# Reordered operations at the seams of a four-stage transformer kernel: products by high parts, projections by token halves, last copies on ScalarE

## The diff under test

Four places are touched. In stage b the second token half of the first expert's up products runs all products with the high part of x first, and those with its low part behind them. At the start of stage c the projections go in the order keys half 0, queries half 0, keys half 1, queries half 1, with the turning of token half 1 behind the first projection; ScalarE and VectorE copy in that order, the two `keep_warm` products stand ahead of the first stacking, the first stacking waits for the third copy in place of the second, and the stackings of group 1 (`later`) come behind the second pair of scores in place of the first. At the end of stage c ScalarE copies the last sums in place of VectorE, and 1 in place of 3 `keep_warm` products stands ahead of the last turn. In the seam to stage d VectorE takes the statistics of each token half directly behind that half's division.

```diff
--- before.py
+++ after.py
@@ -327,6 +327,12 @@
             return 6 + e % 2
+        PROJECTIONS = ((1, 0), (0, 0), (1, 1), (0, 1))
+
+        def projection_bank(keys, h):
+
+            return 2 + 2 * (1 - keys) + h
+
         def turned_half(h):
             return ps[:, XT_BANK + h, 0:T // 2]
@@ -621,6 +627,19 @@
                 for f in quarters:
                     c = slice(f * P, f * P + P)
                     three(ps[:, bank + f, x], w_hi[:, c], w_lo[:, c], xth[:, x], xtl[:, x]).then_inc(done, 1)
+
+
+            def second_parts(k, bank, w_hi, w_lo, quarters, done):
+                x = columns(1)
+                pe.wait_ge(xh_ready[k], 2)
+                for f in quarters:
+                    c = slice(f * P, f * P + P)
+                    pe.matmul(ps[:, bank + f, x], w_hi[:, c], xth[:, x], start=True, stop=False)
+                    pe.matmul(ps[:, bank + f, x], w_lo[:, c], xth[:, x], start=False, stop=False)
+                pe.wait_ge(xl_ready[k], 2)
+                for f in quarters:
+                    c = slice(f * P, f * P + P)
+                    pe.matmul(ps[:, bank + f, x], w_hi[:, c], xtl[:, x], start=False, stop=True).then_inc(done, 1)
             def a_project(p, bank):
@@ -883,7 +902,7 @@
             first_half("b", 0, rounded("b", 0)[:, 0], rest_of("b", 0)[:, 0], range(NF))
             to_channels("b", (1,))
             keep_warm(4, 1)
-            second_half("b", 0, rounded("b", 0)[:, 0], rest_of("b", 0)[:, 0], range(NF), f_up["b"])
+            second_parts("b", 0, rounded("b", 0)[:, 0], rest_of("b", 0)[:, 0], range(NF), f_up["b"])
             pe.wait_ge(xt_ready["b"], 1)
             for t in range(NB):
                 last = pe.matmul(ps[:, LOGIT_BANK["b"], t * E0:t * E0 + E0], xt[:, t * P:t * P + P], r0w[:],
@@ -990,25 +1009,24 @@
                         last.then_inc(c_zt, 1)
             warm_seam("c", 5)
-            to_channels("c")
-            keep_warm(5, 1)
-
-            for bank, w in ((2, w1k), (4, w1q)):
-                for h in range(2):
-                    pe.wait_ge(xt_ready["c"], h + 1)
-                    pe.matmul(ps[:, bank + h, 0:T // 2], w[:], xt[:, columns(h)], start=True,
-                              stop=True).then_inc(c_qk_ps, 1)
+            to_channels("c", (0,))
+            for i, (keys, h) in enumerate(PROJECTIONS):
+                if i == 1:
+                    to_channels("c", (1,))
+                pe.wait_ge(xt_ready["c"], h + 1)
+                pe.matmul(ps[:, projection_bank(keys, h), 0:T // 2], (w1k if keys else w1q)[:], xt[:, columns(h)],
+                          start=True, stop=True).then_inc(c_qk_ps, 1)
+            keep_warm(7, 2)
             pe.wait_ge(const, CONST_SEL)
-            pe.wait_ge(c_hi, 2)
-            pe.wait_ge(c_lo, 2)
+            pe.wait_ge(c_hi, 3)
+            pe.wait_ge(c_lo, 3)
             c_stacked(0, 6, 1)
-            keep_warm(7, 2)
             pe.wait_ge(c_hi, 4)
             pe.wait_ge(c_lo, 4)
             c_stacked(0, 1, 0)
             keep_warm(7, 3)
-            later = {0: (0, 1), 2: (2,), 4: (3,), 5: (4,), 6: (5,)}
+            later = {1: (0, 1), 2: (2,), 4: (3,), 5: (4,), 6: (5,)}
             for m in range(STEPS + 2):
                 c_max_scores(m)
                 for u in later.get(m, ()):
@@ -1053,7 +1071,7 @@
                     c_back(q - (NQ * QUADS - 4))
             for g in range(4):
                 c_weighted_values(NQ * TILES - 4 + g)
-            keep_warm(5, 3)
+            keep_warm(5, 1)
             c_back(NQ - 1)
             keep_warm(5, 4)
@@ -1090,8 +1108,8 @@
         @block.scalar
         def _(act):
-            def to_channels(k):
-                for h in range(2):
+            def to_channels(k, halves=(0, 1)):
+                for h in halves:
                     act.wait_ge(xt_ps, 2 * "abcd".index(k) + h + 1)
                     if k in "abd":
                         act.activation((xtha if k == "a" else xth)[:, columns(h)], turned_half(h),
@@ -1197,11 +1215,13 @@
                     comb_rows("b")
             act.activation(spare[:], neghalf[:], ACT.Exp)
-            to_channels("c")
-            for i in range(4):
-                keys, h = 1 - i // 2, i % 2
+            to_channels("c", (0,))
+            for i, (keys, h) in enumerate(PROJECTIONS):
                 act.wait_ge(c_qk_ps, i + 1)
-                act.activation(chi[:, keys, columns(h)], ps[:, 2 + i, 0:T // 2], ACT.Copy).then_inc(c_hi, 1)
+                act.activation(chi[:, keys, columns(h)], ps[:, projection_bank(keys, h), 0:T // 2],
+                               ACT.Copy).then_inc(c_hi, 1)
+                if i == 0:
+                    to_channels("c", (1,))
             act.wait_ge(const, CONST_ALL)
             def c_keys(n, heads, bank):
@@ -1235,6 +1255,9 @@
                 act.activation(pt1[:, m % PRING, :], ps[:, SCORE_BANK["exp", m], :], ACT.Exp, scale=SC1).then_inc(c_exp, 1)
+            act.wait_ge(c_pv, NQ * TILES)
+            for h in range(2):
+                act.activation(zt[:, NQ - 1, columns(h)], ps[:, 7, columns(h)], ACT.Copy).then_inc(c_z, 1)
             act.activation(spare[:], neghalf[:], ACT.Gelu)
             to_channels("d")
             for f in range(2):
@@ -1310,11 +1333,11 @@
-                dve.wait_ge(centred, "abcd".index(k))
-                norm_stats(0, tile, ready, halves=(0,))
                 if k == "b":
+                    dve.wait_ge(centred, "abcd".index(k))
+                    norm_stats(0, tile, ready, halves=(0,))
                     last_weighted(k, 1)
-                norm_stats(0, tile, ready, halves=(1,))
+                    norm_stats(0, tile, ready, halves=(1,))
                 def stream(t):
                     return dst[k][:, t, :]
@@ -1606,10 +1629,9 @@
             norm_seam("b", "c", lambda t: ps[:, t, 0:C], f_back["b"])
-            for i in range(4):
-                keys, h = 1 - i // 2, i % 2
+            for i, (keys, h) in enumerate(PROJECTIONS):
                 dve.wait_ge(c_hi, i + 1)
-                dve.tensor_tensor(clo[:, keys, columns(h)], ps[:, 2 + i, 0:T // 2],
+                dve.tensor_tensor(clo[:, keys, columns(h)], ps[:, projection_bank(keys, h), 0:T // 2],
                                   chi[:, keys, columns(h)].bitcast(F32), ALU.subtract).then_inc(c_lo, 1)
             dve.wait_ge(const, CONST_ALL)
             dve.wait_ge(c_stack_ps, 1)
@@ -1668,12 +1690,11 @@
             for n in range(NQ - 1):
                 dve.wait_ge(c_zt, n + 1)
                 c_normalise(n, n, slice(0, NB)).then_inc(c_att, 1)
-            dve.wait_ge(c_pv, NQ * TILES)
-            for h in range(2):
-                dve.tensor_copy(zt[:, NQ - 1, columns(h)], ps[:, 7, columns(h)]).then_inc(c_z, 1)
+            dve.wait_ge(centred, "abcd".index("c"))
             for h, half in enumerate(HALVES):
                 dve.wait_ge(c_zt, NQ + h)
                 link(c_normalise(NQ - 1, h, half))
+                norm_stats(0, lambda t: att[:, t, :], halves=(h,))
             norm_seam("c", "d", lambda t: att[:, t, :])
```

## The program it belongs to

```python
def _layernorm(x):                      # no gain, no bias, eps 1e-5
    ...
def _L0_attn_ref(x, Wq, Wk, Wv, Wo):    # 16 query heads, 4 key/value heads of 64, rotary, causal
    ...
def _L0_ffn_ref(x, ...):                # shared expert + 8 experts of 512, top 2, tanh gelu
    ...
def _L1_attn_ref(x, w_Q, w_K, w_V):     # 16 heads of 8, no mask, no output projection
    q = (x @ w_Q).reshape(Bs, Ts, H, HD).transpose(0, 2, 1, 3)
    k = (x @ w_K).reshape(Bs, Ts, H, HD).transpose(0, 2, 1, 3)
    v = (x @ w_V).reshape(Bs, Ts, H, HD).transpose(0, 2, 1, 3)
    scores = jnp.einsum('bhtd,bhsd->bhts', q, k) / jnp.sqrt(jnp.asarray(HD, x.dtype))
    probs = jax.nn.softmax(scores, axis=-1)
    attn = jnp.einsum('bhts,bhsd->bhtd', probs, v)
    return attn.transpose(0, 2, 1, 3).reshape(Bs, Ts, H * HD)
def _L1_ffn_ref(x, ...):                # gelu router, 4 experts of 512, top 2, exact gelu
    ...
x = L0_attn_x                           # (8, 512, 128) float32
x = x + _layernorm(_L0_attn_ref(_layernorm(x), ...))     # stage a
x = x + _layernorm(_L0_ffn_ref(_layernorm(x), ...))      # stage b
x = x + _layernorm(_L1_attn_ref(_layernorm(x), ...))     # stage c
x = x + _layernorm(_L1_ffn_ref(_layernorm(x), ...))      # stage d
return x
```

## Baseline

| | before |
|---|---|
| median of 3 runs | 285.58 us (284.36 to 285.87) |
| the profiled execution | 284.32 us |
| span of its slowest core (4) | 282.5 us |
| PE busy | 265.3 us (94%) |
| DVE busy | 190.7 us (67%) |
| ACT busy | 182.7 us (65%) |
| POOL busy | 116.0 us (41%) |
| granted TensorE clock, mean by core | 0.989 to 0.997 |
| chain that ended last | PE 67%, ACT 12%, DVE 11%, issue 5% |

### One profiled run, no edit

One profiled execution on the slowest core, in us unless ns is written; L12 is line 12 of the kernel. 1 busy time (PEld: TensorE's weight loads), 2 busy tenths in 40 slices (PEclk: granted clock), 3 DMA queues, 4 the chain that ended last, 5 costly groups with the idle time before them and its releaser, 6 DMA issues.

```text
span 282.5 us, 4893 instructions; the slowest of 8 cores (281.0 to 282.5 us)
## 1 busy us (share of the span) xinstructions
PE 265.3 (94%) x1712; PEld 178.7 (63%) x1712; DVE 190.7 (67%) x433; ACT 182.7 (65%) x373; POOL 116.0 (41%) x104
## 2 busy tenths in 40 slices
PE   7897999999999897999999999999999999799992
PEld 2584777677777655888888854454555443398682
DVE  3674566665666575596867675989889633819866
ACT  2328767777677642998888706958666777189740
POOL 4689999999940013010009049980000000504001
PEclk9799999999999999999999999999999999999999
DMA  6647787900000470003620000000000000000001
GB/s 133 183 111 176 194 179 175 249 21 2 3 1 2 63 237 0 2 0 86 162 56 0 0 0 2 0 0 0 2 0 0 2 2 0 0 2 0 0 2 37
DMA packets 11486, 14.74 MB, mean 52 GB/s; under 512 B 2835, under 2 KB 5293, under 8 KB 11462
## 3 DMA queue, kind: packets, MB, share of 16 engines
q1 hardware_dynamic: 11238, 14.10, 20.0%
q10 hardware_dynamic: 192, 0.26, 0.4%
q0 software_dynamic: 32, 0.07, 0.2%
HBM read 11.52 MB, written 0.28 MB: 42 GB/s over the span
## 4 chain that ended last, share of the span: by engine, by line
PE 67%; ACT 12%; DVE 11%; issue 5%; POOL 2%; DMA 1%; ACTq 0%; DVEq 0%; POOLq 0%
PE ps L600 9%; PE ps L602 8%; PE ps L601 8%; PE ps L962 6%; PE ps L973 6%; PE ps L714 5%; ACT pb L1115 5%; PE ps L701 5%; PE ps L932 4%; PE ps L679 3%; ACT kst L1211 3%; ACT ptt L1125 3%; DVE st L1273 2%; DVE nm L1369 2%; POOL rstd L453 2%
## 5 line engine op out<-in xcount | busy, mean ns | idle before, releaser
L453 POOL TENSOR_TENSOR rstd<-mv,neghalf 128x2 f32<-128x2 f32 x16 | 11.4, 716 | 107.6 <-DVE mv L1282 107.2
L1115 ACT ACTIVATE pb<-ps,nm 128x256 f32<-128x256 f32 (+2 forms) x64 | 33.4, 528 | 19.5 <-DVE nm L1369 19.5
L1478 DVE TENSOR_TENSOR hidl<-hid,hidh 128x1024 fp32r<-128x1024 f32 x26 | 31.6, 1225 | 20.7 <-ACT hidh L1181 20.5
L1369 DVE TENSOR_REDUCE nm<-ps 128x2 f32<-128x512 f32 (+3 forms) x32 | 25.6, 822 | 27.9 <-PE ps L679 26.2
L1235 ACT ACTIVATE pt<-ps 128x512 f32<-128x512 f32 x64 | 34.1, 600 | 15.2 <-PE ps L962 14.3
L1624 DVE TENSOR_REDUCE nm<-ps 128x2 f32<-128x1024 f32 x32 | 38.2, 1222 | 4.3 <-PE ps L932 4.0
L588 PE MATMUL ps<-still 128*128 128x512 bf16 x86 | 26.5, 421 | 3.7 <-DVE mv L1282 1.9
L1181 ACT ACTIVATE hidh<-hid 128x1024 fp32r<-128x1024 f32 x26 | 27.6, 1061 | 0.8
L1125 ACT ACTIVATE ptt<-ps 128x384 f32<-128x384 f32 (+1 forms) x48 | 25.2, 529 | 3.1 <-PE ps L701 2.1
L1177 ACT ACTIVATE hid<-ps,f0b 128x512 f32<-128x512 f32 x36 | 23.1, 679 | 4.0 <-PE ps L602 3.9
L714 PE MATMUL ps<-ptt,v 128*64 128x128 f32 x320 | 22.8, 280 | 2.0 <-ACT ptt L1125 1.0
(11 more groups left out here) (257 smaller groups left out, 588.0 us busy)
## 6 DMA issues: line engine op xcount, KB each, us to landing
f0w<-f0w SPq DMA_DIRECT2D x12, 256.0 KB, 4.4
f1w<-f1w SPq DMA_DIRECT2D x8, 256.0 KB, 7.1
combb<-rows SPq DMA_DIRECT2D x8, 256.0 KB, 4.0
q<-oab SPq DMA_DIRECT2D x30, 64.0 KB, 3.1
f0w_late<-f0w SPq DMA_DIRECT2D x6, 256.0 KB, 6.2
wo<-wo SPq DMA_DIRECT2D x4, 128.0 KB, 5.0
k<-oab SPq DMA_DIRECT2D x6, 64.0 KB, 2.0
x<-x SPq DMA_DIRECT2D x2, 128.0 KB, 2.9
```

The costliest lines, as they stand in the source:

```text
L1115: act.activation(pb[:, n % 3, s, c], ps[:, s_bank(n, s), c], ACT.Exp, bias=nm[:, n % 4, k:k + 1], accum_out=sums[:, n % 8, k:k + 1]).then_ ...
L1478: dve.tensor_tensor(hidl[:, e % 2, two, :], hid[:, e % 2, two, :], hidh[:, e % 2, two, :].bitcast(F32), ALU.subtract).then_inc(f_lo[k], 1)
```

## Forecast, written ahead of the run

TensorE is busy nearly throughout, but at the places touched the end hangs on ScalarE or VectorE. Terms 0 + 0.6 - 0.15 = +0.45 us, less a doubt, gave 285.9 us, range 284.5 to 287.0.

## Timing with the edit

Change in run time: +0.4%.

The changed kernel takes 285.77 us (median of 20 runs) where the kernel before, on the same chip, takes 284.81 us (20 runs). The ratio is 1.004, with a 95% interval of 1.0029 to 1.005: 0.8 to 1.4 us slower; it is taken over the executions with an undisturbed clock alone (18 and 19 of the 20), the two medians over all. The profiled execution's slowest core spans 284.2 us (282.5 us before).

A forecast was written before the change was run, and what follows sets the result against it.

The forecast's parts named there:

- Start of stage c: Start of stage c: stacking behind the second pair of scores starts ScalarE's sixteen copies later, on the chain; +0.6 us.
- a doubt: Start of stage c: earlier queries might win back part of the loss; about 0.1 us taken off the sum.
- Stage b: Stage b: high parts first start TensorE about 0.5 us earlier, but ScalarE's gelus can't follow; worth 0.
- End of stage c: End of stage c: ScalarE copies, two warming products fewer (about 0.1 us) and statistics by halves; together -0.15 us.
- two gains: End of stage c: fewer warming products give about 0.1 us, statistics by halves an earlier first power; together -0.15 us.

## Looking back

### Why the time was in the predicted range, and which term was mis-sized

The changed kernel is 0.4% slower (ratio 1.0029 to 1.005, about 1.1 us). The main cause is one line of the diff: the stackings of head group 1 were moved behind the second pair of scores. With that line alone put into the kernel before, the start of ScalarE's run of copies in stage c moved 0.71 us later and the kernel took 1.0028 (1.0013 to 1.0042) of its time; with that line alone taken back from the changed kernel, 0.70 us of the 0.82 us at this place came back. The second cause is a reciprocal of VectorE that starts 0.49 us later behind the last turn; it came with the changed end of stage c alone, put into the kernel before.

The prediction was 285.9 us, with +0.45 us as the sum of its terms, and the measured time, 285.77 us, is in its range. That it came within 0.13 us is luck. It was added to a time of the kernel before of 285.58 us, the median of three runs, where twenty runs give 284.81 us. This start was 0.8 us too high, and the change itself 0.7 us too small: about +1.1 us was measured, more than twice the forecast sum. The direction was right, but one term of the sum was too small, one had the wrong sign, and stage b wasn't free.

- Start of stage c, forecast +0.6 us, measured +0.82 us. The mechanism held: the run of sixteen copies on ScalarE is the chain there, it is released by the stacking, and the stacking waited behind two pairs of scores. ScalarE's idle time ahead of the run grew from 0.84 to 1.55 us, and the delay went through undiminished: the copy of the values, the first exponential and the last sums all stayed at the same distance from the run, within 0.01 us. VectorE's maxima came earlier for nothing, as was said. Two things were missing from the size. The line alone cost 0.71 us and not 0.6: the second pair of scores started 0.14 us after the end of the key copy that it needs, where the forecast had 0.08 us, and the working's 0.64 us had been rounded down. The other 0.12 us is of the new order of the projections, for which the forecast had even taken about 0.1 us off as a doubt. The last key half was copied third and not second, so the first stacking started later, and ScalarE, which takes the first key copy, the query copy and the next key copy in a row, became what the first pair of scores waits for. This reason is read from the trace; the 0.12 us is in all four kernels that have the new order and in none of the others, but the order was not run by itself.
- Stage b, forecast 0, measured +0.1 us. TensorE's earlier start was eaten by its wait for the gelu (0.83 us ahead of the weight load in place of 0.15 us), as forecast. The small loss seems to be in the order: the first quarter's sum is now complete only after eight products with the high part of x, and the first gelu waited 0.24 us for it. This too was not run by itself; the 0.1 us is in the four kernels that have the new order and in none of the others.
- End of stage c, forecast -0.15 us, measured +0.27 us. This step failed. Its two gains were there: 0.11 us from the copy to the turn and 0.11 us on the statistics by halves. Of the first, 0.07 us is TensorE taking up the turn sooner after the copy, with two warming products fewer, and 0.04 us is a shorter copy. It took for granted that the reciprocal starts as soon as the turn is done. It started 0.41 us after its wait was met.

What that 0.41 us is: with VectorE's wait for the centring (GpSimd's shift of the stream, done 69 us earlier) put directly ahead of the last division, its wait for the turn became a separate instruction of VectorE, and VectorE stood idle there for 4.2 us. What the runs show is a delay that comes and goes with the place of an instruction-fetch packet. In the three kernels with the late reciprocal (0.90 to 0.91 us behind the turn) the packet came 0.6 to 1.0 us after the reciprocal's start, on all cores. With eight small instructions more ahead of the same two waits the 0.91 us fell to 0.54 us, and the packet came 15 us ahead of the reciprocal. In the kernel before, where no separate wait stood ahead of the first reciprocal, it came 15 us ahead as well, and the reciprocal followed the turn by 0.42 us. With the wait for the centring moved ahead of the earlier divisions it came 8 us ahead, and the reciprocal started 0.48 us after the turn.

The explanation that fits is that VectorE stopped at the separate wait with the next block of its instructions still to be taken up. It is inferred, not shown, and so is that the packet belongs to VectorE: the profile doesn't name the engine. Two things in the records speak for both. The packet moves when VectorE's program alone is changed. And two earlier packets of the queue come on every core of every kernel when VectorE has begun 185 and 310 to 313 of its records (waits included), about 127 apart, which puts the next near record 440; the separate wait is its record 443. In the kernels where the packet came early, no unmet separate wait stood between VectorE and that place any more, so the block could have been taken up ahead of time.

The Trainium skill, page "Runtime: NRT & Kernel Launch", section "Instruction fetch mechanics", says that each engine's sequencer fetches its next block through a DMA queue of its own while it executes the current one, and that a crossing of a block is "mostly hidden". The trace agrees for the kernel before, where nothing is seen of it at this place; if the explanation above holds, the crossing behind the separate wait was 0.37 us in the open, on the chain. That page of the Trainium skill gives blocks of 16 KiB; the packets of the queue seen here are 8 KB each (10 packets, 0.08 MB), and only those of the other instruction queue are 16 KB (14 packets, 0.23 MB).

What stays open: the stretches explain the changed kernel (1.19 us, where the runs give 0.8 to 1.4 us). For the kernel with both places mended they give 0.1 us where the runs give 0.03 to 0.7 us, and for the one with only the end of stage c changed 0.26 us where the runs give 0.1 to 0.9 us: inside both intervals, but near their lower ends. The time up to the second normalisation ahead of stage b differs by 1.1 to 2.5 us between the cores of one execution, in code that is the same in all kernels, and may hold the rest. Also open are the 0.12 and 0.06 us by which the reciprocal stayed late with the eight instructions added and with the wait moved.

### What to carry to other kernels

Take the starting value of a forecast as seriously as its terms: here three runs gave one that was 0.8 us off, more than the forecast change. Before an operation is moved behind another on an engine in program order, ask what it releases: here a pair of products of 0.7 us stood in front of the one product that starts sixteen copies on the engine that sets the pace, and the delay stayed whole over 100 us. Where a chain passes an engine that has been idle, look at which wait the instruction carries itself and which became a separate instruction ahead of it: put waits that were met long ago at an earlier place, so that the last wait rides on the instruction that needs it. When a total is close to the scatter of the runs, take stretches between stations on all cores: they agreed to 0.03 us and told apart losses of 0.1 us.

### What the runs showed of the hardware that was not expected

- VectorE can take 0.41 us from a met wait to its next instruction, where 0.04 to 0.05 us is usual, behind a separate wait (on all eight cores; 0.39 to 0.40 us in the two other kernels with the same program of VectorE at this place). Eight 128x1 memsets (0.17 us together, in idle time) ahead of the wait took 0.37 us of it away.
- The same piece of the chain takes almost exactly the same time on every core: from the second normalisation ahead of stage b to the first gelu 5.98 to 5.99 us on the eight cores of the kernel before, 6.07 to 6.10 us on those of the changed one.
- ScalarE copies 128x256 of PSUM in 0.38 us, VectorE in 0.42 us; with the copies back to back 0.66 and 0.76 us for two. So the move to ScalarE gained 0.04 us on this chain.
